# An eight-head attention rebuilt in pairs on halves of the matmul array, inside a nine-layer network in one launch

## What was changed

In the eight-head attention the features are written twice, on rows 0 to 63 and 64 to 127 (`x3_twice`), and Wq and Wk, and two copies of Wv, lie on the two row groups, so that a query product and the key product of the same features, and two value products, are issued as neighbours on disjoint rows. The ones row goes away; biases are added in the evictions. Keys keep the layout of queries (`kt1`, not zero-padded), and the scores of two heads are issued alternately on the two row groups. Weights times values alternate the two heads of a pair on the two column halves, and the down projection of a pair follows two pairs later instead of at the end. In the patch embedding, the weight is loaded once and copied on chip, the products of the second image half follow the first directly, and the epilogue comes after both. Filler counts change at six places. The exponential of the first router moves behind the first expert pair's gelu, and in the last layer `features3(i + 1)` moves ahead of `up3(i, 1)`.

```diff
@@ -299,10 +307,13 @@
                 load("rows_in", rows128[COL_LN + i:COL_LN + i + 1, 0:D], a[n].unsqueeze(0))
+            for col, n in ((COL_Q, "q"), (COL_K, "k"), (COL_V, "v")):
+                load("rows_in", rows128[col:col + 4, :], a[f"L1_attn_b{n}"].rearrange("(c k) -> c k", c=4))
             load("rows_in", rows128[COL_LN + 3:COL_LN + 4, D:P], a["L3_ffn_ln2_w"].unsqueeze(0))
-            for i, n in enumerate("qkv"):
-                load("l1_in", a1_w[0:D, i, :], a[f"L1_attn_W{n}"])
-                load("l1_in", a1_w[D:D + 1, i, :], a[f"L1_attn_b{n}"].unsqueeze(0))
+            load("l1_in", a1_w[0:D, 0, :], a["L1_attn_Wq"])
+            load("l1_in", a1_w[D:P, 0, :], a["L1_attn_Wk"])
+            for s in range(2):
+                load("l1_in", a1_w[s * D:(s + 1) * D, 1, :], a["L1_attn_Wv"])
             load("l1_in", a1_wu[:, :, :], a["L1_attn_Wu"].rearrange("(c k) d -> k c d", c=4))
...
@@ -413,9 +424,7 @@
             pool.wait_ge(*nth("x1_tr"))
-            for h in range(8):
-                last = pool.memset(key_pads[:, h, :], 0.0)
-            last.then_inc(sem("keys_zeroed"), 1)
+            pool.memset(by_pos1(out_t[:, :, :])[:, :, :, 0:1], 0.0).then_inc(sem("a1_first_zeroed"), 1)
             pool.memset(w13_e[:, :, :, :], 0.0).then_inc(sem("w13_ends_zeroed"), 1)
...
@@ -482,8 +494,8 @@
                 act.activation(px_of(1, 6, t), pixels(1, 6, t), ACT.Copy).then_inc(sem("px_by_act"), 1)
-                if t == 0:
-                    act.wait_ge(sem("tok_b_in"), W["tok_b_in"])
+            act.wait_ge(sem("tok_b_in"), W["tok_b_in"])
+            for t in range(2):
                 for n in (2 * t, 2 * t + 1):
...
@@ -535,34 +547,37 @@
             centre(hs[2], "x3")
-            evac(xt[2][0:D, :], bank[2][0:D, :], "x3_tr", 1, "x3t_ready")
-            act.wait_ge(sem("keys_zeroed"), 1)
+            evac(x3_twice[:, :], bank[2][:, :], "x3_tr", 1, "x3t_ready")
             for c in range(4):
-                evac(qt1[:, c, :], bank[c % 2][:, :], "q1_mm", c + 1, "qt1_ready")
-                evac(key_pads[D:P, 2 * c + 1, :], bank[2 + c % 2][D:P, :], "k1_mm", c + 1, "k1_odd")
+                evac(qt1[:, c, :], bank[c % 2][:, :], "q1_mm", c + 1, "qt1_ready", ACT.Identity,
+                     bias=cols128[:, COL_Q + c:COL_Q + c + 1])
+                if c >= 2:
+                    evac(kt1[:, c, :], bank[2 + c % 2][:, :], "k1_mm", c + 1, "k1_by_act", ACT.Identity,
+                         bias=cols128[:, COL_K + c:COL_K + c + 1])
             for half in range(2):
+                for q in (2 * half, 2 * half + 1):
+                    evac(v1[:, q, :], bank[q][:, :], "v1_mm", q + 1, "v1_ready")
                 blocks = slice(16 * half, 16 * half + 16)
                      scale=1.0 / 8.0)
-                if half == 0:
-                    for q in range(Q):
-                        evac(v1[:, q, :], bank[q][:, :], "v1_mm", q + 1, "v1_ready")
-            for b in range(10):
-                if 2 <= b < 8:
-                    act.wait_ge(sem("a1_av"), b - 1)
-                if b < 8:
-                    evac(att_t[:, b % 2, :], bank[4 + b % 4][:, :], "a1_tr", b + 1, "a1_att_t")
-                c = (b - 3) // 2
-                if b >= 3 and b % 2:
-                    evac(out_t[:, c, :], bank[c][:, :], "a1_av", 2 * c + 2, "a1_out")
+            def heads_out(c):
+                evac(by_pos1(out_t[:, c:c + 1, :])[:, 0, :, 1:SEQ],
+                     bank[c % 3][:, :].rearrange("p (g j) -> p g j", j=SEQ)[:, :, 1:SEQ], "a1_av", c + 1, "a1_out",
+                     ACT.Identity, bias=cols128[:, COL_V + c:COL_V + c + 1])
+            for h in range(8):
+                if h >= 4:
+                    act.wait_ge(sem("a1_av"), h // 2 - 1)
+                evac(att1[:, h % 4, :], bank[4 + h % 4][:, :], "a1_tr", h + 1, "a1_att_t")
+                if h >= 3 and h % 2:
+                    heads_out((h - 3) // 2)
+            heads_out(3)
             evac(x4_twice[:, :], bank[1][:, :], "x4n_tr", 1, "x4nt_ready")
-            evac(small[:, 0, 0:Q * NE].rearrange("p (q e) -> p q e", q=Q),
-                 small[:, 1, 0:Q * NE].rearrange("p (q e) -> p q e", q=Q), "r1_shifted", 1, "r1_exp", ACT.Exp)
             table_for(ACT.Gelu)
...
@@ -575,7 +590,12 @@
             act.wait_ge(sem("f1_bias_ready"), 1)
-            for i in range(NE // 2):
+            gelu1(0)
+            table_for(ACT.Exp)
+            evac(small[:, 0, 0:Q * NE].rearrange("p (q e) -> p q e", q=Q),
+                 small[:, 1, 0:Q * NE].rearrange("p (q e) -> p q e", q=Q), "r1_shifted", 1, "r1_exp", ACT.Exp)
+            table_for(ACT.Gelu)
+            for i in range(1, NE // 2):
                 gelu1(i)
...
@@ -754,14 +774,18 @@
-            dve.wait_ge(sem("tok_w_in"), 32)
-            dve.tensor_copy(tok_w[:, 0:PATCH_STEP, D:2 * D], tok_nat[:, PATCH_STEP:2 * PATCH_STEP, :])\
+            dve.wait_ge(sem("tok_w_in"), 16)
+            for group in range(2):
+                dve.tensor_copy(tok_w[group * PATCH_H:(group + 1) * PATCH_H, 0:PATCH_STEP, D:2 * D],
+                                tok_nat[0:PATCH_H, PATCH_STEP:2 * PATCH_STEP, :]).then_inc(sem("tok_w_split"), 1)
+            dve.tensor_copy(tok_nat[PATCH_H:P, PATCH_W - 1, :], tok_nat[0:PATCH_H, PATCH_W - 1, :])\
                .then_inc(sem("tok_w_split"), 1)
                 dve.tensor_copy(px_of(9, PATCH_STEP, t), pixels(9, PATCH_STEP, t)).then_inc(sem("px_by_dve"), 1)
+            for t in range(2):
                 for n in (2 * t, 2 * t + 1):
...
@@ -874,19 +898,19 @@
-            dve.wait_ge(sem("keys_zeroed"), 1)
-            for c in range(4):
+            for c in range(2):
                 dve.wait_ge(sem("k1_mm"), c + 1)
-                dve.tensor_copy(key_pads[0:D, 2 * c, :], bank[2 + c % 2][0:D, :]).then_inc(sem("k1_even"), 1)
-                if c == 3:
-                    dve.wait_ge(sem("s1_comp"), 4)
-                    shift(slice(0, 16), "a1", strict_bias[:, :])
-                if c:
-                    for h in (2 * c - 2, 2 * c - 1):
-                        compact(h, 4 + h % 4, "s1")
+                dve.tensor_scalar(kt1[:, c, :], bank[2 + c][:, :], cols128[:, COL_K + c:COL_K + c + 1], None, ALU.add)\
+                   .then_inc(sem("k1_by_dve"), 1)
+            for h in range(4):
+                compact(h, 4 + h % 4, "s1")
+            dve.wait_ge(sem("s1_comp"), 4)
+            shift(slice(0, 16), "a1", strict_bias[:, :])
+            for h in (4, 5):
+                compact(h, 4 + h % 4, "s1")
             normalize(slice(0, 16), "a1", 1, zero_first=True)
-            compact(6, 6, "s1")
-            compact(7, 7, "s1")
+            for h in (6, 7):
+                compact(h, 4 + h % 4, "s1")
             dve.wait_ge(sem("s1_comp"), 8)
...
@@ -1187,8 +1211,8 @@
             pe.wait_ge(sem("masks_b"), 2)
-            stay_busy(0, 14)
-            pe.wait_ge(sem("tok_w_split"), 2)
+            stay_busy(0, 22)
+            pe.wait_ge(sem("tok_w_split"), 5)
             groups = [(group, slice(group * PATCH_H, (group + 1) * PATCH_H)) for group in range(2)]
...
@@ -1211,16 +1235,14 @@
                             last.then_inc(sem("tok_mm"), 1)
-                stay_busy(4, 4)
-                pe.wait_ge(*nth("ident_ready"))
-                for n in (2 * t, 2 * t + 1):
-                    q = IMG_ORDER[n]
-                    pe.wait_ge(sem("h0t_ready"), n + 1)
-                    pe.transpose(tiles(5)[:, q, :], qt0[:, tok(q)], ident[0:D, 0:D]).then_inc(sem("h0_tr"), 1)
-                stay_busy(4, 5)
-            stay_busy(4, 8)
+                stay_busy(4, 2 + 5 * t)
+            pe.wait_ge(*nth("ident_ready"))
+            for n, q in enumerate(IMG_ORDER):
+                pe.wait_ge(sem("h0t_ready"), n + 1)
+                pe.transpose(tiles(5)[:, q, :], qt0[:, tok(q)], ident[0:D, 0:D]).then_inc(sem("h0_tr"), 1)
+            stay_busy(4, 13)
             loaded("rows_in")
...
@@ -1280,7 +1302,10 @@
             stay_busy(0, 11)
-            to_features(xs[2], 2, "x3_ready", "x3_tr")
+            for q in range(Q):
+                pe.wait_ge(*tile_of("x3_ready", q))
+                last = pe.transpose(bank[2][:, tok(q)], ln3_twice[:, q, :], ident[:, :])
+            last.then_inc(sem("x3_tr"), 1)
             stay_busy(0, 2)
...
@@ -1290,37 +1315,44 @@
+            lower, upper = slice(0, D), slice(D, P)
+            def keys1(c):
+                if c < 2:
+                    pe.wait_ge(sem("k1_by_dve"), c + 1)
+                else:
+                    pe.wait_ge(sem("k1_by_act"), c - 1)
             def project1(c):
                 if c >= 2:
                     pe.wait_ge(sem("qt1_ready"), c - 1)
-                pe.matmul(bank[c % 2][:, :], a1_w[:, 0, c * P:(c + 1) * P], xt[2][:, :], start=True, stop=True)\
+                    keys1(c - 2)
+                feats = slice(c * P, (c + 1) * P)
+                pe.matmul(bank[c % 2][:, :], a1_w[lower, 0, feats], x3_twice[lower, :], start=True, stop=True)\
```

(134 more changed lines are left out.)

## The program it belongs to

```python
h = _L0_tok_ref(x, weight, bias)            # patches of 64x25 pixels, step 12, one product, gelu
...
def _L1_attn_ref(x, Wq, bq, Wk, bk, Wv, bv, Wu, bu):   # t = 8 tokens, h = 8 heads of e = 64
    q = (x @ Wq + bq).reshape(b, t, h, e)
    k = (x @ Wk + bk).reshape(b, t, h, e)
    v = (x @ Wv + bv).reshape(b, t, h, e)
    scores = jnp.einsum('bihe,bjhe->bhij', q, k) / jnp.sqrt(e)
    scores = jnp.where(j >= i, -jnp.inf, scores)
    scores = jnp.where(i == 0, 0.0, scores)
    att = jnp.where(i == 0, 0.0, jax.nn.softmax(scores, axis=-1))
    out = jnp.einsum('bhij,bjhe->bihe', att, v).reshape(b, t, h * e)
    return out @ Wu + bu
...
# _L1_ffn_ref: 8 experts, top 2 of a softmax; _L2_attn_ref: 4 heads; _L3_ffn_ref: 4 heads, then 8 experts
```

## Where the time went without the edit

| | before |
|---|---|
| device time, median of 3 runs | 323.88 us (320.69 to 325.03) |
| time of the profiled execution | 321.47 us, span in the trace 318.7 us |
| TensorE busy | 290.6 us (91%) |
| VectorE busy | 135.2 us (42%) |
| ScalarE busy | 103.0 us (32%) |
| mean granted TensorE clock, 0 to 17.5 us / 96 to 110 us / the rest | 0.90 / 0.76 / 1.00 |
| first product on image data, first and second half | 11.69 and 20.42 us |
| eight-head attention: first projection to residual sum | 54.19 to 92.26 us |

### One profiled run, no edit

How to read it: one execution, slowest core, us unless ns; L and a number is a source line. 1 busy time by engine, 2 the same in 40 slices (tenths; PEclk the granted TensorE clock), 3 DMA queues, 4 the chain that set the end, 5 groups by cost and what they waited for, 6 DMA issues and landing times.

```text
span 318.7 us, 4080 instructions
## 1 busy us (share of the span) xinstructions
PE 290.6 (91%) x1530; PEld 171.3 (54%) x1530; DVE 135.2 (42%) x399; ACT 103.0 (32%) x216; POOL 34.8 (11%) x58
## 2 busy tenths in 40 slices
PE   5498998998998999997997999999999999799976
PEld 2463555675764679485554554545465547553322
DVE  3224436577126324374375111223071658445423
ACT  1335552324525453335453111111033010307410
POOL 7001701000010200100100000000042120011300
PEclk9899999999996999999999999999999999999999
DMA  7923189995000000000000000000000000000000
GB/s 167 186 70 84 28 206 164 157 155 73 2 0 0 2 0 3 0 0 2 0 0 2 0 0 0 0 0 0 3 1 0 2 0 0 0 2 0 1 0 17
DMA packets 31886, 10.58 MB, mean 33 GB/s; under 512 B 30434, under 2 KB 31545, under 8 KB 31868
## 3 DMA queue, kind: packets, MB, share of 16 engines
q1 hardware_dynamic: 31436, 9.46, 19.7%
q10 hardware_dynamic: 432, 0.88, 1.1%
HBM read 10.21 MB, written 0.13 MB: 32 GB/s over the span
## 4 chain that ended last, share of the span: by engine, by line
PE 71%; DVE 16%; ACT 4%; DMA 3%; POOL 2%; issue 2%; SPq 0%; DVEq 0%; ACTq 0%
PE bank L1517 17%; PE bank L1388 5%; PE bank L1170 4%; PE bank L1398 3%; DMA region_a<-in_x_dram 3%; PE bank L1626 3%; PE bank L1628 3%; PE bank L1210 2%; PE bank L1352 2%; PE bank L1447 2%; PE bank L1316 2%; POOL rs L409 2%; PE bank L1508 2%; PE bank L1466 2%; ACT region_b L454 1%
## 5 line engine op out<-in xcount | busy, mean ns | idle before, releaser
L1170 PE MATMUL bank<-other_b,ident_b 128*128 128x512 bf16 x267 | 65.4, 389 | 4.0 <-POOL other_b L389 3.3
L1517 PE MATMUL bank<-w2s,region_b 128*128 128x512 f32 (+1 forms) x120 | 54.0, 592 | 0.0
L454 ACT ACTIVATE region_b<-bank 128x512 f32<-128x512 f32 (+4 forms) x45 | 25.1, 567 | 83.4 <-PE bank L1508 48.8
L1170 PEld LDWEIGHTS bank<-other_b,ident_b 128*128 128x128 bf16 x267 | 25.7, 101 | 34.2 <-issue 5.6
L1517 PEld LDWEIGHTS bank<-w2s,region_b 128*128 128x128 f32 x120 | 21.6, 190 | 21.5 <-issue 21.5
L409 POOL TENSOR_TENSOR rs<-var,half_neg 128x4 f32<-128x4 f32 x12 | 12.1, 1010 | 164.7 <-DVE var L714 126.4
L1029 DVE TENSOR_TENSOR region_b<-x,upath 128x512 f32<-128x512 f32 x17 | 11.7, 692 | 38.7 <-PE bank L1508 38.3
L460 ACT ACTIVATE xc<-h,mv 128x64 f32<-128x64 f32 x32 | 8.5, 344 | 27.4 <-DVE var L714 26.9
L454 ACT ACTIVATE region_a<-bank 128x512 f32<-128x512 f32 (+2 forms) x25 | 14.1, 599 | 9.2 <-DVE region_a L1000 2.9
L454 ACT ACTIVATE att_t<-bank 128x512 f32<-128x512 f32 x16 | 9.4, 597 | 14.3 <-PE bank L1352 6.0
L1508 PEld LDWEIGHTS bank<-ident,region_b 128*128 128x128 f32 x68 | 8.3, 141 | 9.5 <-issue 7.4
(11 more groups left out here) (310 smaller groups left out, 422.3 us busy)
## 6 DMA issues: line engine op xcount, KB each, us to landing
w2s<-in_L_ffn_w2s_dram SPq DMA_DIRECT2D x2, 2032.0 KB, 23.6
region_a<-in_x_dram SPq DMA_DIRECT2D x4, 448.0 KB, 10.1
f_w<-in_L_ffn_W_dram SPq DMA_DIRECT2D x4, 256.0 KB, 5.5
region_c<-in_L_tok_weight_dram ACTq DMA_DIRECT2D x2, 400.0 KB, 5.7
w_nat<-in_L_ffn_w_dram SPq DMA_DIRECT2D x2, 256.0 KB
w2e_nat<-in_L_ffn_w_dram SPq DMA_DIRECT2D x1, 340.0 KB
w_end<-in_L_ffn_w_dram SPq DMA_DIRECT2D x2, 84.0 KB
padded<-in_L_attn_Wq_dram SPq DMA_DIRECT2D x1, 128.0 KB
```

The source lines that it names most:

```text
L454: return act.activation(dst, src, func, **kw).then_inc(sem(done), 1)
L1170: pe.matmul(bank[b][:, :], ident_b[:, :], bc(other_b[:, :], 1, 4), start=True, stop=True)
L1517: last = pe.matmul(bank[4 + q][:, :], z_t[:, s, tok(q)], weights, start=first, stop=final, skip_group_check=True)
```

## A guess before measuring

The prediction took TensorE to bound the eight-head attention; 9 us there, 1.5 us in the expert layer, 1.6 us in the last layer and 2 us in the front made 14 us, giving 309 us, range 303 to 315 us.

## On the chip

The edit saved 4.0% of the run time.

The changed kernel takes 309.83 us (median of 4, 308.91 to 311.13) against 322.7 us (320.69 to 325.03) for the kernel before in the same comparison: a ratio of 0.9601, 95% interval 0.9516 to 0.9687, so 4.0% faster. The profiled execution of the change was the slowest of its four (311.13 us), that of before one of the quicker ones (321.47 us), so the two spans differ by only 318.7 - 309.5 = 9.2 us.

The account below looks back on a forecast made before the run.

Parts of the forecast that it names:

- Main cause: Eight-head attention: pairs on disjoint halves take 13 us of TensorE work out, of which 9 us is counted as gain.
- Attention, size: Eight-head attention: 9 us gain counted, since VectorE's chain and ScalarE's evictions become the limit before the last score.
- Front: Start of kernel: second image set no longer waits for the first's epilogue; up to 4 us, counted as 2 us.
- Expert layer: Start of expert layer: more filler ahead keeps the clock from falling for its first eight products; about 1.5 us gain.
- Last layer: Last layer: transposes move ahead of the products that wait 0.84 us for them, twice; 1.6 us gain.

## Afterwards

### Why the prediction was right, and which step of it failed

Forecast were 309 us and 14 us of gain; measured were 309.83 us and 12.9 us. The total was right, its parts less so: the front had the wrong sign, the expert layer gave twice its term, and the attention came out short. In the two profiled executions the stages add up to 9.2 us; the medians lie further apart, since the profiled execution of the change was the slowest of its four and that of before (321.47 us) under its median of 322.7 us. So 9.2 us can be told by stage and 3.7 us cannot, and that the total came so near is in part luck: against 4.2 us too much for the front, 1.3 us too much for the attention and 1.2 us of loss that no term held stand only 1.7 us too little for the expert layer and these 3.7 us.

**Main cause: right.** The step was that products on disjoint row groups or column halves run at the same time, that this takes about 13 us of TensorE work out of the eight-head attention, and that VectorE and ScalarE let some 9 us through. The attention went from 38.07 to 30.33 us, and that is the main cause of the faster kernel. The work taken out was near the forecast: the 64 score instructions fell from 8.4 to 4.6 us of busy time, the 64 of weights times values from 8.1 to 4.4 us where the clock was held, the values from 3.8 to 2.1 us, and queries and keys (4.2 and 4.1 us before) now share 4.0 us. With queries, keys and values on the same rows and the two heads of a pair issued one after the other, the attention took 34.97 us and the kernel 314.85 us (ratio to before 0.9815, against 0.9601). With the pairs kept and the clock held up by filler, it took 28.77 us: 9.3 us saved, near the 9 us counted. Of these, 6.2 us are shown to be the neighbours on different halves. The other 3.1 us came with two heads issued in one go and with the rest of the rebuilding (keys without zeroed copies, biases in the evictions, the down projection between the pairs); they were not taken apart, but two heads in a row on different halves still overlapped in part, and the scores and weights times values, 3.4 us shorter than before even so, would account for all of them.

**Attention, size: short by 1.3 us.** The forecast held that VectorE would become the limit before the last score, and the chain did pass through VectorE from 67 to 74 us. What it left out: TensorE, now done early, stands idle there and comes back at a granted clock of 0.50. That cost the attention 1.6 us, shown by nine fillers in the waits, with which the attention took 28.77 us and the kernel 307.63 us.

**Front: wrong, in sign.** The step that failed was "I count 2 us" for the second image half no longer waiting for the first's epilogue. The forecast had seen that the head weights (small weights of later layers, which TensorE transposes early), still being issued at 34.4 us, would hold TensorE, and took that for a cap on the gain. It was a loss instead: TensorE waited 2.98 us, its clock fell to 0.52, the 13 fillers behind took 5.69 us instead of 2.97 us, and the attention began 2.2 us later than before. With the front alone put back the kernel took 307.24 us; with 13 fillers more ahead of the wait, 307.32 us; the changed kernel took 309.83 and, once more, 310.05 us. What the front could give came without the new order: with the old order back and the single load of the patch weight kept, the first pixel product started at 10.26 us instead of 11.69 us, 44 instructions behind it took 2.97 us instead of 4.61 us, and the attention began 2.0 us earlier than before. That the single load did this was not shown by a run of its own. The Trainium skill, "TensorE: Matmul & The Clock Gate", Part 1, has it that the array's clock drops to half when TensorE has been idle and returns with activity; both stretches behind an idle one agree, at 0.50 to 0.52; the falls without an idle stretch, told of at the end, do not fit it.

**Expert layer: mis-sized.** The term was 1.5 us for a clock that no longer falls, read from the first eight products alone. It measured 34.82 - 31.63 = 3.2 us from residual sum to residual sum. Those eight products went from 3.79 to 1.99 us, but in the kernel before TensorE was busy at the low clock for longer:

```profile
99.40:105.00 5.60, 5.60 (x15) 1.66 (x15) 4.10 (x15) 4.12 (x7) 0.40 (x1) 0.50 0.00 0
```

Half of these 5.60 us, 2.8 us, is an estimate of what the clock cost here. The first gelu also no longer waits behind the router's exponential; the two were not taken apart by a run.

**Last layer: right.** The term was 2 x 0.84 = 1.6 us for transposes ahead of the products that wait for their copies; 36.87 - 35.20 = 1.7 us were measured.

**Not forecast.** Between expert layer and tree the changed kernel lost 1.2 us in the profiled execution: 15 fillers took 5.08 us where they took 3.40 us before, at a granted clock of 0.65 from 118.4 to 123.3 us. The changed kernel once more, and with both fillers, showed the same 5.08 us; with the front put back, with either filler alone and with the halves one after the other it was 3.40 us, though none of these edits touches that stretch. What decides it stays open, and part of what these kernels gained over the changed one lies here.

### What to carry to other kernels

Two products that use half the rows or half the columns of the array are worth issuing as neighbours on different halves; read the gain from the union of their busy time, not from the duration of one. An experiment that only issues such products in another order did not take all of their overlap away here; putting both on the same half did so for queries, keys and values. When a stage gets shorter, look for what TensorE now reaches too early: here a wait of 3 us for weights put the work behind it at half clock, and the transposes behind it came 3.7 us later (43.37 us against 39.66 us with filler ahead of the wait). A gain that a transfer caps can so turn into a loss, unless the transfer moves too or filler bridges the wait. Here the wait itself could also have come later, since the weights belong to later layers; no run tried that.

### What the runs showed of the hardware that was not expected

The granted clock fell without an idle stretch. In the changed kernel with filler added both ahead of the head weights and in the waits between scores and transposes, TensorE was busy in all of the 8.9 us from 44.0 to 52.9 us, and the clock was at 0.86 and then 0.50; two of its four executions had a higher mean clock (0.994, 305.75 and 306.00 us, against 0.983). In the changed kernel the same was seen at 118.4 us, behind 5.4 us of unbroken work, and again in its rerun and with both fillers. So a busy TensorE alone did not keep the 2.4 GHz level. The same instructions ran without a fall in other executions: with the filler ahead of the head weights alone, the stretch before the attention and the 15 fillers after the expert layer (3.40 us) both kept the full clock. Why it fell in some is open.

Products on different halves overlapped without being issued as neighbours. At full clock the eight column-half instructions of one head's weights times values took 1.09 us in the kernel before, and sixteen of two heads in alternation took the same 1.09 us in the changed kernel. Sixteen issued one head after the other, on the two halves, took 1.58 us, so the second eight added 0.49 us. The trace shows where the time went: within a head most instructions start 0.11 us apart, and the second head's first starts 0.49 us after the first head's, ahead of the last three that were issued before it. Likewise a projection on the lower rows started at 60.70 us, ahead of three score instructions on the upper rows that were issued before it. So the order of issue set how much of the two halves overlapped, and for these column halves alternation gave all of it.
